# A graph network's first pass over the edges: the angles of a block move into a PSUM bank, the edge terms get one bank in place of two

## The chip, the cores and the metric

The kernel runs on one core of a Trainium2 chip. The metric is the device time of one execution in microseconds (us), the median over several runs. Engines are named as the profile names them: PE is TensorE (PEld its weight loads), DVE is VectorE, ACT is ScalarE, POOL is GpSimd, SP is SyncE, whose queue issues DMAs here. SBUF is the on-chip memory that all engines use; PSUM is the accumulator memory, 8 banks of 128 partitions x 512 float32, which TensorE writes and VectorE and ScalarE read and write.

## What is computed

A graph of 12,500 nodes with 128 features and 212,500 edges goes through an attention layer over the edges, a layer norm, two graph convolutions, and a second layer norm. The change lies in what is computed once for each edge before the attention:

```
rel_t     = last_update[src] - t
rel_t_enc = cos(rel_t[:, None] * time_w[None, :] + time_b)      # 32 numbers an edge
edge_attr = concatenate([rel_t_enc, msg], axis=-1)              # 32 + 64
e = edge_attr @ We                                              # 128 numbers an edge
k = k_all[src] + e
v = v_all[src] + e
```

Scores, softmax over each target node's edges, the weighted sum and the rest of the network follow, and none of it is touched.

## The kernel before

The program runs in stages, with a barrier of all engines between them: node tables, the **edge pass** (`edge_pass`, L389 to L899), the attention, a node stage, and twice a convolution and a node stage. Only the edge pass changes. It does two jobs side by side.

*The first job* makes the k and v rows of all edges. It goes over 104 blocks of 2048 edges (128 partitions x 16 columns). For block b:

- POOL gathers 16 times 128 rows of the node table (k, v and last_update of the source node) into `ring`, which has room for three blocks (L539). It starts block b once block b-3 has been stored (L535).
- VectorE makes the angles (`angles`, L844): `rel` (L846), `arg` = rel x time_w (L848), `arg` + time_b (L851). It waits there for the gathers of the block. ScalarE computes the whole number of cycles in two steps (`cycles`, L551, L553), VectorE takes them off in two steps (`reduced`, L855, L858, the second into `zz`), ScalarE takes the absolute value and the sine (`encode`, L559, L562), which lands in `rec` beside the 64 message numbers that SP has loaded (L506).
- The block is then worked in four quarters q = 0 to 3. TensorE turns four 128x96 pieces of `rec` (`turn`, L612) into a bank of `psT`, ScalarE copies that to `eaT` (`turned`, L547), TensorE multiplies by `we` into a bank of `psE` (`product`, four matmuls, L623), and VectorE adds the bank onto the k and the v half of the ring (`add`, L865). SP stores each quarter as it is added (L522).

`psT` and `psE` have two banks each, and quarter n (counted over all blocks, n = 4b + q) uses bank n % 2. A product waits until the add that last read its bank is done (`added`, L621).

*The second job* sorts the edges' keys for the later stages. It is cut into 415 units that are spread evenly over 510 places, five to a block, so most blocks have four units and one empty place. The commonest unit (`stage`, L735 and L736) is two VectorE instructions with a ScalarE copy (L584) in front. A "turn" of the sort is 16 TensorE transposes and has no VectorE instruction. Its data lies in a PSUM tensor of four banks, `psS`. With two banks of `psT` and two of `psE`, all eight are in use.

The order on each engine is written out by hand, and instructions run in that order. VectorE's, for block b, with `pieces(p)` for what lies in place p:

```
angles(b)   pieces(5b)   reduced(b)   pieces(5b+1)   pieces(5b+2)
add(b,0)   pieces(5b+3)   add(b,1)   pieces(5b+4)   add(b,2)   add(b,3)
```

TensorE's: `pieces(5b)`, `pieces(5b+1)`, turn 0, turn 1, product 0, `pieces(5b+2)`, turn 2, product 1, `pieces(5b+3)`, turn 3, product 2, `pieces(5b+4)`, product 3. So a VectorE unit may lie between add 0 and add 1 and between add 1 and add 2, and none ever lies between add 2 and add 3. Counted from the list of units: place 5b+4 holds a VectorE unit in 77 of the 104 blocks and none in 27; place 5b+3 holds none in 28.

Of the kernel before, what the change touches and what calls it, by code (L numbers as in the profile page):

```python
# [388 lines left out]
def edge_pass(nc, st, a, c, kd, ks, times, order, records, acc, kvtab, kvtab2, btab, nodes, breaks, breaks_back):  # L389
# [8 lines left out]
    def two(f, name, *more):  # L398
        return [f(f"{name}{k}", *more) for k in range(2)]
# [28 lines left out]
    rec = two(sb, "rec", [P, BC, ATT])  # L428
    eaT = two(sb, "eaT", [ATT, 4 * P])
    rel = sb("rel", [P, BC])  # L430
    arg = sb("arg", [P, BC, TDIM])
    cyc = sb("cyc", [P, BC, TDIM])
    zz = sb("zz", [P, BC, TDIM])
    buf = sb("buf", [P, 2 * SLOTS])
# [30 lines left out]
    def psum(name, width=512):  # L465
        return st.enter_context(nc.psum_tensor("e_" + name, [P, width], F32))

    psT, psE = two(psum, "psT"), two(psum, "psE")
    psS = psum("psS", 2048)
    keys = [kd, ks]  # L470

    small, ids_ready, consts = sem("small"), sem("ids_ready"), sem("consts")
# [69 lines left out]
    @block.scalar  # L542
    def _(act):
        def turned(q):
            act.wait_ge(ea_turned, q + 1)
            wait_used(act, e_ready, q - 1)
            nc.scalar.copy(eaT[q % 2][:], psT[q % 2][0:ATT, :]).then_inc(eaT_ready, 1)  # L547

        def cycles(b):
            act.wait_ge(angle_ready, b + 1)  # L550
            nc.scalar.activation(cyc[:], arg[:], ACT.Copy, bias=MAGIC, scale=INV_TWO_PI).then_inc(cyc_step, 1)  # L551
            act.wait_ge(cyc_step, b + 1)
            nc.scalar.activation(cyc[:], cyc[:], ACT.Copy, bias=-MAGIC, scale=1.0).then_inc(cyc_ready, 1)  # L553

        def encode(b):
            wait_used(act, ea_turned, 4 * (b - 1))
            act.wait_ge(zz_ready, b + 1)
            enc = rec[b % 2][:, :, MSG:ATT]
            nc.scalar.activation(enc, zz[:], ACT.Abs).then_inc(abs_ready, 1)  # L559
            act.wait_ge(abs_ready, b + 1)  # L560

            nc.scalar.activation(enc, enc, ACT.Sin, bias=c["half_pi"][:, 0:1], scale=-1.0).then_inc(enc_ready, 1)  # L562

        def unit(u):

            if units[u][0] == "mark":
                act.wait_ge(unit_done, vector_units[u + 1])
                act.dma_start(nodes[1:1 + P * SLOTS].rearrange("(p c) -> p c", c=SLOTS), node_now).then_inc(marked, 16)
                act.dma_start(nodes[0:1].rearrange("(o c) -> o c", o=1), c["half_pi"][0:1, 0:1]).then_inc(marked, 16)
                act.wait_ge(marked, 32)  # L570
                act.dma_start(node_before, nodes[0:P * SLOTS].rearrange("(p c) -> p c", c=SLOTS)).then_inc(before_in, 16)
            if units[u][0] == "break":
                act.wait_ge(unit_done, vector_units[u + 1])
                act.dma_start(breaks.rearrange("(p c) -> p c", c=SLOTS), node_now).then_inc(breaks_stored, 16)
                act.dma_start(breaks_back.rearrange("(p c) -> p c", c=SLOTS), node_before).then_inc(breaks_stored, 16)
            if following[u] not in STAGES:
                return
            nxt = units[u + 1]
            if units[u][0] == "turn":
                act.wait_ge(sort_turned, turns_done[u + 1])  # L580
                nc.scalar.copy(halves(X[stage_of[u + 1] % 2], nxt)[1], halves(psS[:], nxt)[1]).then_inc(sort_taken, 1)
            else:
                act.wait_ge(unit_done, vector_units[u + 1])
                nc.scalar.copy(halves(psS[:], nxt)[0], halves(X[stage_of[u + 1] % 2], nxt)[0]).then_inc(sort_taken, 1)  # L584

        def pieces(place):
            for u in here(place):
                unit(u)

        for b in range(BLOCKS):  # L590
            cycles(b)
            pieces(5 * b)
            encode(b)
            pieces(5 * b + 1)
            turned(4 * b)
            turned(4 * b + 1)
            pieces(5 * b + 2)
            turned(4 * b + 2)
            pieces(5 * b + 3)
            turned(4 * b + 3)  # L600
            pieces(5 * b + 4)

    @block.tensor
    def _(pe):
        def turn(b, q):
            if q == 0:
                pe.wait_ge(enc_ready, b + 1)
                pe.wait_ge(message_in[b % 2], message_count(b))
            n = 4 * b + q
            wait_used(pe, eaT_ready, n - 1)  # L610
            for j in range(4):
                m = nc.tensor.transpose(psT[n % 2][0:ATT, j * P:(j + 1) * P], rec[b % 2][:, 4 * q + j, :], c["ident"][:])  # L612
            m.then_inc(ea_turned, 1)

        def message_count(b):
            return 16 * (b // 2 + 1) + (16 if b == BLOCKS - 1 else 0)

        def product(b, q):
            n = 4 * b + q
            pe.wait_ge(eaT_ready, n + 1)  # L620
            wait_used(pe, added, n - 1)  # L621
            for j in range(4):
                m = nc.tensor.matmul(psE[n % 2][:, j * D:(j + 1) * D], eaT[n % 2][:, j * P:(j + 1) * P], we[:], start=True, stop=True)  # L623
            m.then_inc(e_ready, 1)

        def unit(u):
            kind, k, i = units[u]
            if kind == "count":
                pe.wait_ge(unit_done, vector_units[u + 1])
                h = hot[i % 2]  # L630
                for g in range(HCOLS // 8):
                    m = nc.tensor.matmul(psS[:, k * 512:k * 512 + 8 * HH], h[:, g, 0:HV, :].rearrange("p v c -> p (v c)"), h[:, g, HV:HV + HH, :].rearrange("p v c -> p (v c)"),
                                         start=i == 0 and g == 0, stop=True, skip_group_check=True)
                m.then_inc(counted, 1)
            elif kind == "spread":
                pe.wait_ge(unit_done, vector_units[u])
                nc.tensor.matmul(psS[:, 1024 + k * 512:1024 + k * 512 + HH * HV], c["ones"][:], rows_of[:].rearrange("p h v -> p (h v)"),
                                 start=True, stop=True).then_inc(spread, 1)
            elif kind == "turn":
                pe.wait_ge(unit_done, vector_units[u])  # L640
                x = X[stage_of[u] % 2]
                for h in range(TCH):
                    m = nc.tensor.transpose(psS[:, h * P:(h + 1) * P], x[:, h * P:(h + 1) * P], c["ident"][:])
                m.then_inc(sort_turned, 1)

        pe.wait_ge(small, 64)
        def pieces(place):
            for u in here(place):
                unit(u)

        for b in range(BLOCKS):
            pieces(5 * b)
            pieces(5 * b + 1)
            turn(b, 0)
            turn(b, 1)
            product(b, 0)
            pieces(5 * b + 2)
            turn(b, 2)
            product(b, 1)
            pieces(5 * b + 3)  # L660
            turn(b, 3)
            product(b, 2)
            pieces(5 * b + 4)
            product(b, 3)

    @block.vector
    def _(dve):
# [176 lines left out]
        def angles(b):  # L844
            dve.wait_ge(gathered[b % 3], 16 * BC * (b // 3 + 1))
            nc.vector.tensor_tensor(rel[:], ring[:, b % 3, :, KE], times[:, b * BC:(b + 1) * BC], ALU.subtract).then_inc(angle_step, 1)  # L846
            dve.wait_ge(angle_step, 3 * b + 1)
            nc.vector.tensor_tensor(arg[:], rel[:].unsqueeze(2).broadcast_to([P, BC, TDIM]),  # L848
                                    tw[:].unsqueeze(1).broadcast_to([P, BC, TDIM]), ALU.mult).then_inc(angle_step, 1)
            dve.wait_ge(angle_step, 3 * b + 2)  # L850
            nc.vector.tensor_tensor(arg[:], arg[:], tb[:].unsqueeze(1).broadcast_to([P, BC, TDIM]), ALU.add).then_inc(angle_ready, 1)  # L851

        def reduced(b):
            dve.wait_ge(cyc_ready, b + 1)
            nc.vector.scalar_tensor_tensor(arg[:], cyc[:], -TWO_PI_HI, arg[:], ALU.mult, ALU.add).then_inc(angle_step, 1)  # L855
            wait_used(dve, abs_ready, b)
            dve.wait_ge(angle_step, 3 * b + 3)
            nc.vector.scalar_tensor_tensor(zz[:], cyc[:], -TWO_PI_LO, arg[:], ALU.mult, ALU.add).then_inc(zz_ready, 1)  # L858

        def add(b, q):  # L860

            n = 4 * b + q
            at = ring[:, b % 3, 4 * q:4 * q + 4, 0:KE].rearrange("p c (t d) -> p c t d", t=2)
            dve.wait_ge(e_ready, n + 1)
            nc.vector.tensor_tensor(at, at, psE[n % 2][:].rearrange("p (c d) -> p c d", d=D).unsqueeze(2).broadcast_to([P, 4, 2, D]),  # L865
                                    ALU.add).then_inc(added, 1)

        for r in rec:
# [867 lines left out]
```

## Time and profile before

| what | value |
|---|---|
| median of 3 runs | 9597.03 us (9591.62 to 9612.82) |
| the profiled execution | 9587.86 us, span 9586.1 us |
| edge pass in its span | about 150 to 2351 us |
| attention, then node stages and convolutions | to about 4550 us, then to the end |
| busy shares of the span | PE 53%, DVE 72%, ACT 36%, POOL 70% |

A row of the profile names line, engine and operation, and out<-in by the program's names of tiles; then how often, the busy time and mean duration, and after a bar the idle time of the engine just before these instructions with what ended it. A row of the timeline gives start and duration in us; xN means that N instructions were merged in the row, and what stands in brackets is the idle time ahead of the first, with its releaser. The k and v ring is listed as `acc`, whose space it borrows.

### The profile page before, as it was taken

The numbers are of one execution on the slowest core, as the hardware profiler recorded it, in microseconds if no ns is written. First come the engines' busy times: TensorE is split into PE (matmuls) and PEld (weight loads), VectorE is DVE, ScalarE is ACT, GpSimd is POOL, SyncE is SP. The second block draws the span as 40 slices with busy tenths as digits, with TensorE's granted clock in tenths as the row PEclk, the third lists the DMA queues.
The fourth block names the chain that finished last, engine by engine and source line by source line (L and its number), as shares of the span: only waits on it lengthen the run. The fifth ranks groups of instructions, "written<-read, shape, count | busy, mean of one in ns | idle before, by whom it ended". The sixth has DMA issues, their size and how long they took to land. (4 is left out here: it accounts for less than half of the span.)

```text
span 9586.1 us, 150516 instructions
## 1 busy us (share of the span) xinstructions
PE 5081.0 (53%) x31508; PEld 4371.0 (46%) x31509; DVE 6944.8 (72%) x23201; ACT 3441.5 (36%) x10808; POOL 6746.3 (70%) x6988
## 2 busy tenths in 40 slices
PE   4444444544888888888744444444454444444441
PEld 4444433444777767776633333333343333333331
DVE  4887778777998998998666666666655666666666
ACT  1344434443988888888521111111121000000001
POOL 3777777776777777777157777777746777777773
PEclk8666666666999999999855555555565555555555
DMA  6777878776333333334322222222242222222224
GB/s 153 216 230 230 234 235 235 228 230 193 106 106 106 106 106 104 106 106 102 63 50 53 53 53 53 53 53 53 53 43 52 53 53 53 53 53 53 53 53 49
DMA packets 848531, 1013.74 MB, mean 106 GB/s; under 512 B 389819, under 2 KB 680215, under 8 KB 847866
## 3 DMA queue, kind: packets, MB, share of 16 engines
q0 software_dynamic: 276992, 682.58, 28.5%
q1 hardware_dynamic: 514633, 321.44, 11.4%
q10 hardware_dynamic: 56752, 7.85, 0.6%
q8 instruction: 75, 1.23, 0.1%
q14 instruction: 79, 0.64, 0.0%
HBM read 757.74 MB, written 253.64 MB: 106 GB/s over the span
## 5 line engine op out<-in xcount | busy, mean ns | idle before, releaser
L1620 POOL DMA_INDIRECT c_g<-ltab,c_rec x3520 | 3342.4, 950 | 1157.2 <-issue 987.8
L1653 PE MATMUL c_psA<-c_g,c_hot 128*128 128x128 f32 x7040 | 1822.1, 440 | 2670.1 <-DVE c_hot L1698 2670.1
L1653 PEld LDWEIGHTS c_psA<-c_g,c_hot 128*128 128x128 f32 x7040 | 1567.3, 328 | 2924.6 <-DVE acc L1695 2858.4
L1000 POOL DMA_INDIRECT a_g<-kvtab,a_row x1760 | 1688.3, 959 | 566.7 <-issue 464.2
L539 POOL DMA_INDIRECT acc<-kvtab,ks x1664 | 1672.1, 1005 | 506.8 <-issue 501.6
L1673 DVE SCALAR_TENSOR_TENSOR c_junk<-iota,c_rec,regA 128x128 f32<-128x128 f32 x3520 | 1030.9, 349 | 1056.2 <-DMA c_g<-ltab,c_rec 1055.6
L1628 ACT COPY c_rec<-records 128x8 f32 (+1 forms) x880 | 173.0, 197 | 3973.1 <-DVE c_hot L1698 3961.7
L1695 DVE TENSOR_TENSOR acc<-acc,c_psA 128x128 f32 x3520 | 991.1, 282 | 533.7 <-issue 499.8
L1698 DVE TENSOR_SCALAR c_hot<-iota,c_rec,c_gate 128x128 f32<-128x128 f32 x3520 | 1218.7, 347 | 0.0
L612 PE MATMUL e_psT<-ident,e_rec 128*96 128x128 f32 x1664 | 384.3, 393 | 948.0 <-ACT e_rec L562 948.0
L1043 ACT ACTIVATE a_wv<-a_g,a_wv 128x64 f32<-128x64 f32 x3520 | 881.6, 332 | 0.0
L612 PEld LDWEIGHTS e_psT<-ident,e_rec 128*96 128x96 f32 x1664 | 292.4, 185 | 978.5 <-ACT e_rec L562 968.2
L623 PE MATMUL e_psE<-e_we,e_eaT 96*128 96x128 f32 x3328 | 636.9, 354 | 143.5 <-ACT e_eaT L547 120.4
L865 DVE TENSOR_TENSOR acc<-acc,e_psE 128x1024 f32<-128x1024 f32 x416 | 498.3, 1216 | 253.9 <-PE e_psE L623 253.4
L1082 PE MATMUL a_psQ<-regA,a_hotT 128*128 x3520 | 515.2, 290 | 310.6 <-ACT a_hotT L1014 245.8
L623 PEld LDWEIGHTS e_psE<-e_we,e_eaT 96*128 96x128 f32 x3328 | 577.6, 261 | 199.7 <-ACT e_eaT L547 171.6
L1082 PEld LDWEIGHTS a_psQ<-regA,a_hotT 128*128 128x128 f32 x3520 | 438.8, 196 | 403.3 <-issue 402.1
L1113 PE MATMUL a_psA<-a_wv,a_hot 128*128 128x132 f32 x3520 | 525.8, 295 | 63.5 <-ACT a_wv L1043 61.3
L1161 DVE TENSOR_TENSOR_SCAN a_best<-a_cut,a_best,a_psS 34x512 f32<-34x512 f32 x440 | 554.8, 1261 | 0.0
L1113 PEld LDWEIGHTS a_psA<-a_wv,a_hot 128*128 128x128 f32 x3520 | 456.5, 201 | 144.0 <-DVE acc L1188 92.4
L584 ACT COPY e_psS<-e_buf 128x1024 f32<-128x1024 f32 x314 | 325.1, 1036 | 452.9 <-DVE e_buf L736 423.8
L735 DVE TENSOR_TENSOR e_buf<-e_psS,e_buf 128x1024 f32<-128x1024 f32 x328 | 400.2, 1220 | 76.0 <-ACT e_psS L584 58.0
(226 smaller groups left out, 8751.6 us busy)
## 6 DMA issues: line engine op xcount, KB each, us to landing
kvtab<-acc SPq DMA_DIRECT2D x416, 512.0 KB
c_g<-ltab,c_rec POOLq DMA_INDIRECT x3520
e_rec<-in_edge_attr SPq DMA_DIRECT2D x103, 512.0 KB
a_g<-kvtab,a_row POOLq DMA_INDIRECT x1760
acc<-kvtab,ks POOLq DMA_INDIRECT x1664
ltab<-s_trow SPq DMA_DIRECT2D x28, 451.5 KB, 4.0
kvtab<-n_kv SPq DMA_DIRECT2D x14, 899.5 KB, 4.8
a_cut<-breaks SPq DMA_DIRECT2D x440, 4.0 KB
```

The source lines that it names most:

```text
L539: nc.gpsimd.indirect_dma_start(out=ring[:, b % 3, j, :], out_offset=None, in_=kvtab, in_offset=bass.IndirectOffsetOnAxis(ks[:, at:at + 1]. ...
L612: m = nc.tensor.transpose(psT[n % 2][0:ATT, j * P:(j + 1) * P], rec[b % 2][:, 4 * q + j, :], c["ident"][:])
L623: m = nc.tensor.matmul(psE[n % 2][:, j * D:(j + 1) * D], eaT[n % 2][:, j * P:(j + 1) * P], we[:], start=True, stop=True)
L1000: nc.gpsimd.indirect_dma_start(out=g[r][:, j, :], out_offset=None, in_=kvtab2, in_offset=bass.IndirectOffsetOnAxis(row[r][:, j:j + 1].bitc ...
L1043: m = nc.scalar.activation(w[:, j, at:at + CH], g[r][:, j, D + h * CH:D + (h + 1) * CH], ACT.Copy, scale=w[:, j, at + CH:at + HW])
L1082: m = nc.tensor.matmul(psQ[:, j * D:(j + 1) * D], hotT[r % 2][:, j * P:(j + 1) * P], q_all[:, bass.ds(bs[j], 1), :].rearrange("p o d -> p ...
L1113: m = nc.tensor.matmul(sums(r, j), hot[r][:, j, :], wv[r % 2][:, j, 0:n], start=True, stop=True)
L1620: nc.gpsimd.indirect_dma_start(out=g[r][:, j, :], out_offset=None, in_=ltab, in_offset=bass.IndirectOffsetOnAxis(rec[r][:, j, 0:1].bitcast ...
L1653: m = nc.tensor.matmul(psA[r][:, j * D:(j + 1) * D], hot[r % 2][:, j, :], g[r][:, j, 0:D], start=True, stop=True)
L1673: m = nc.vector.scalar_tensor_tensor(junk[:, 4 * (r % 2) + j, :], c["iota"][:], rec[r][:, j, 1:2], s1, ALU.is_equal, ALU.mult, accum_out=z ...
L1695: nc.vector.tensor_tensor(at, at, psA[(r - 3) % 4][:, j * D:(j + 1) * D], ALU.add).then_inc(added, 1)
L1698: m = nc.vector.tensor_scalar(hot[p % 2][:, j, :], c["iota"][:], rec[p][:, j, 1:2], gate[p % 2][:, j:j + 1], ALU.is_equal, ALU.mult)
```

## The change

`arg` is no longer an SBUF tile. It becomes a view of a PSUM bank `psR`. As the eight banks are taken, `psE` gives one of its two banks for that, and all quarters use the one that is left. The wait in `product` becomes `added >= n` in place of `added >= n - 1`: a product may start only when the add of the quarter just before it has read the bank. Line L848 writes the bank from two SBUF inputs (`rel`, `tw`); L851, L855 and L858 have the bank as one of their two inputs; ScalarE's L551 reads it. No instruction is added, removed or moved on any engine; the order above stays as it is, and one more wait appears, on the product of quarter n = 1, where `added >= 0` needed none.

```
-    arg = sb("arg", [P, BC, TDIM])
...
-    psT, psE = two(psum, "psT"), two(psum, "psE")
+    psT, psE, psR = two(psum, "psT"), psum("psE"), psum("psR")
     psS = psum("psS", 2048)
+    arg = psR[:].rearrange("p (c t) -> p c t", t=TDIM)
...
         def product(b, q):
             n = 4 * b + q
             pe.wait_ge(eaT_ready, n + 1)
-            wait_used(pe, added, n - 1)
+            wait_used(pe, added, n)
             for j in range(4):
-                m = nc.tensor.matmul(psE[n % 2][:, j * D:(j + 1) * D], eaT[n % 2][:, j * P:(j + 1) * P], we[:], start=True, stop=True)
+                m = nc.tensor.matmul(psE[:, j * D:(j + 1) * D], eaT[n % 2][:, j * P:(j + 1) * P], we[:], start=True, stop=True)
             m.then_inc(e_ready, 1)
...
         def add(b, q):
...
             dve.wait_ge(e_ready, n + 1)
-            nc.vector.tensor_tensor(at, at, psE[n % 2][:].rearrange("p (c d) -> p c d", d=D).unsqueeze(2).broadcast_to([P, 4, 2, D]),
+            nc.vector.tensor_tensor(at, at, psE[:].rearrange("p (c d) -> p c d", d=D).unsqueeze(2).broadcast_to([P, 4, 2, D]),
                                     ALU.add).then_inc(added, 1)
```

In `cycles`, `angles` and `reduced`, `arg[:]` becomes `arg` and nothing else.

## Rows read from the trace of the kernel before

**Rows 1.** Groups by line, 160 to 2360 us (count, busy, mean ns, idle before).

```profile
L539 POOL DMA_INDIRECT acc<-kvtab,ks x1657 | 1665.3, 1005 | 504.8 <-issue 499.6 <-DMA kvtab<-acc 5.2
L865 DVE TENSOR_TENSOR acc<-acc,e_psE 128x1024 f32<-128x1024 f32 x416 | 498.3, 1216 | 253.9 <-PE e_psE L623 253.4
L846 DVE TENSOR_TENSOR e_rel<-acc,times 128x16 f32<-128x16 f32 x104 | 18.5, 178 | 90.0 <-DMA acc<-kvtab,ks 89.7
```

**Rows 2.** POOL's waits in that stretch: total us, times, longest.

```profile
POOL acc L539 <- DMA kvtab<-acc: 5.2, 17, 0.3
```

**Rows 3.** Stretches: PE, PEld, DVE, ACT, POOL busy, granted clock, DMA share, GB/s.

```profile
500.00:1000.00 500.00, 237.48 (x1321) 216.83 (x1322) 389.61 (x406) 208.34 (x285) 380.35 (x393) 0.65 0.79 231
1500.00:2000.00 500.00, 239.36 (x1322) 218.16 (x1321) 394.17 (x409) 206.83 (x284) 380.83 (x392) 0.66 0.80 232
```

**Rows 4.** Timeline (start, us, instruction, idle before): the first block's angles.

```profile
172.34 0.18 DVE L846 TENSOR_TENSOR e_rel<-acc,times 128x16 f32<-128x16 f32 x1 [17.39 <-DMA acc<-kvtab,ks]
```

**Rows 5.** Timeline of block 45, which has units in both places between adds.

```profile
1131.17 1.94 PE L612 MATMUL e_psT<-ident,e_rec 128*96 128x128 f32 x8 [8.97 <-ACT e_rec L562]
...
1133.52 2.08 PE L623 MATMUL e_psE<-e_we,e_eaT 96*128 96x128 f32 x8 [0.40 <-ACT e_eaT L547]
...
1135.39 1.06 PE L612 MATMUL e_psT<-ident,e_rec 128*96 128x128 f32 x4
...
1135.63 1.22 DVE L865 TENSOR_TENSOR acc<-acc,e_psE 128x1024 f32<-128x1024 f32 x1 [0.22 <-PE e_psE L623]
...
1136.24 1.91 PE L623 MATMUL e_psE<-e_we,e_eaT 96*128 96x128 f32 x8
...
1138.69 1.06 PE L623 MATMUL e_psE<-e_we,e_eaT 96*128 96x128 f32 x8
1139.04 1.21 DVE L865 TENSOR_TENSOR acc<-acc,e_psE 128x1024 f32<-128x1024 f32 x1
...
1140.73 1.16 PE L623 MATMUL e_psE<-e_we,e_eaT 96*128 96x128 f32 x8 [0.98 <-ACT e_eaT L547]
...
1142.54 2.34 DVE L865 TENSOR_TENSOR acc<-acc,e_psE 128x1024 f32<-128x1024 f32 x2
```

**Rows 6.** Timeline of block 57, whose place 5b+4 is empty.

```profile
1400.86 2.45 DVE L865 TENSOR_TENSOR acc<-acc,e_psE 128x1024 f32<-128x1024 f32 x2
...
1402.56 1.16 PE L623 MATMUL e_psE<-e_we,e_eaT 96*128 96x128 f32 x8 [0.51 <-ACT e_eaT L547]
1403.75 1.22 DVE L865 TENSOR_TENSOR acc<-acc,e_psE 128x1024 f32<-128x1024 f32 x1 [0.44 <-PE e_psE L623]
```

**Rows 7.** Timeline of block 40, whose place 5b+3 is empty: its second add.

```profile
1038.47 1.22 DVE L865 TENSOR_TENSOR acc<-acc,e_psE 128x1024 f32<-128x1024 f32 x1 [1.34 <-PE e_psE L623]
```

**Rows 8.** Timeline of block 101, where a product waits for an add.

```profile
2304.03 2.35 DVE L865 TENSOR_TENSOR acc<-acc,e_psE 128x1024 f32<-128x1024 f32 x2
...
2305.39 2.05 PE L623 MATMUL e_psE<-e_we,e_eaT 96*128 96x128 f32 x8 [7.26 <-DVE acc L865]
...
2307.48 1.22 DVE L865 TENSOR_TENSOR acc<-acc,e_psE 128x1024 f32<-128x1024 f32 x1 [1.10 <-PE e_psE L623]
```

**Rows 9.** Timeline of block 40: POOL's gathers beside the angles.

```profile
1025.70 1.47 POOL L539 DMA_INDIRECT acc<-kvtab,ks  x1 [0.30 <-issue]
...
1027.47 0.95 POOL L539 DMA_INDIRECT acc<-kvtab,ks  x1 [0.30 <-issue]
...
1028.72 1.22 POOL L539 DMA_INDIRECT acc<-kvtab,ks  x1 [0.30 <-issue]
```

**Rows 10.** Groups by line of the attention, VectorE, 2360 to 4550 us.

```profile
L1139 DVE TENSOR_TENSOR a_hot<-order,iota 128x512 f32<-128x512 f32 x434 | 297.3, 685 | 0.1
L1146 DVE TENSOR_TENSOR a_kk<-a_g,a_psQ 128x512 f32<-128x512 f32 x432 | 296.1, 685 | 61.5 <-DMA a_g<-kvtab,a_row 35.0 <-issue 10.9 <-PE a_psQ L1082 6.2
```

**Rows 11.** Groups by line, ScalarE, 160 to 2360 us.

```profile
L584 ACT COPY e_psS<-e_buf 128x1024 f32<-128x1024 f32 x314 | 325.1, 1036 | 452.9 <-DVE e_buf L736 423.8 <-DVE e_buf L751 18.2 <-DVE e_buf L732 9.3
L581 ACT COPY e_buf<-e_psS 128x1024 f32<-128x1024 f32 x28 | 28.5, 1016 | 61.3 <-PE e_psS L643 61.3
```

More of the change, by code:

```diff
@@ L430, in edge_pass @@
     rel = sb("rel", [P, BC])
-    arg = sb("arg", [P, BC, TDIM])
     cyc = sb("cyc", [P, BC, TDIM])
@@ L466, in psum @@
         return st.enter_context(nc.psum_tensor("e_" + name, [P, width], F32))
-    psT, psE = two(psum, "psT"), two(psum, "psE")
+    psT, psE, psR = two(psum, "psT"), psum("psE"), psum("psR")
     psS = psum("psS", 2048)
+    arg = psR[:].rearrange("p (c t) -> p c t", t=TDIM)
     keys = [kd, ks]
@@ L550, in cycles @@
             act.wait_ge(angle_ready, b + 1)
-            nc.scalar.activation(cyc[:], arg[:], ACT.Copy, bias=MAGIC, scale=INV_TWO_PI).then_inc(cyc_step, 1)
+            nc.scalar.activation(cyc[:], arg, ACT.Copy, bias=MAGIC, scale=INV_TWO_PI).then_inc(cyc_step, 1)
             act.wait_ge(cyc_step, b + 1)
@@ L620, in product @@
             pe.wait_ge(eaT_ready, n + 1)
-            wait_used(pe, added, n - 1)
+            wait_used(pe, added, n)
             for j in range(4):
-                m = nc.tensor.matmul(psE[n % 2][:, j * D:(j + 1) * D], eaT[n % 2][:, j * P:(j + 1) * P], we[:], start=True, stop=True)
+                m = nc.tensor.matmul(psE[:, j * D:(j + 1) * D], eaT[n % 2][:, j * P:(j + 1) * P], we[:], start=True, stop=True)
             m.then_inc(e_ready, 1)
@@ L847, in angles @@
             dve.wait_ge(angle_step, 3 * b + 1)
-            nc.vector.tensor_tensor(arg[:], rel[:].unsqueeze(2).broadcast_to([P, BC, TDIM]),
+            nc.vector.tensor_tensor(arg, rel[:].unsqueeze(2).broadcast_to([P, BC, TDIM]),
                                     tw[:].unsqueeze(1).broadcast_to([P, BC, TDIM]), ALU.mult).then_inc(angle_step, 1)
             dve.wait_ge(angle_step, 3 * b + 2)
-            nc.vector.tensor_tensor(arg[:], arg[:], tb[:].unsqueeze(1).broadcast_to([P, BC, TDIM]), ALU.add).then_inc(angle_ready, 1)
+            nc.vector.tensor_tensor(arg, arg, tb[:].unsqueeze(1).broadcast_to([P, BC, TDIM]), ALU.add).then_inc(angle_ready, 1)
         def reduced(b):
             dve.wait_ge(cyc_ready, b + 1)
-            nc.vector.scalar_tensor_tensor(arg[:], cyc[:], -TWO_PI_HI, arg[:], ALU.mult, ALU.add).then_inc(angle_step, 1)
+            nc.vector.scalar_tensor_tensor(arg, cyc[:], -TWO_PI_HI, arg, ALU.mult, ALU.add).then_inc(angle_step, 1)
             wait_used(dve, abs_ready, b)
             dve.wait_ge(angle_step, 3 * b + 3)
-            nc.vector.scalar_tensor_tensor(zz[:], cyc[:], -TWO_PI_LO, arg[:], ALU.mult, ALU.add).then_inc(zz_ready, 1)
+            nc.vector.scalar_tensor_tensor(zz[:], cyc[:], -TWO_PI_LO, arg, ALU.mult, ALU.add).then_inc(zz_ready, 1)
         def add(b, q):
@@ L864, in add @@
             dve.wait_ge(e_ready, n + 1)
-            nc.vector.tensor_tensor(at, at, psE[n % 2][:].rearrange("p (c d) -> p c d", d=D).unsqueeze(2).broadcast_to([P, 4, 2, D]),
+            nc.vector.tensor_tensor(at, at, psE[:].rearrange("p (c d) -> p c d", d=D).unsqueeze(2).broadcast_to([P, 4, 2, D]),
                                     ALU.add).then_inc(added, 1)
```

## The prediction

> **What bounds the kernel now.** The stages are cut apart by barriers, so only the edge pass can change, and I read it alone. First the groups by line of its stretch: POOL issues the gathers at 1.005 us each, and its idle time ahead of them, 504.8 us, is nearly all its own issue gap of 0.3 us [rows 1]. Its waits for a stored block come to 17 times, never above 0.3 us [rows 2]: the ring never holds it up. So POOL works without a pause through 1664 gathers, 1.005 + 0.304 = 1.31 us each, some 2179 us, which is the length of the pass but for the first block's start and the last block's end. POOL is the bound. VectorE is close behind. It is 78 to 79% busy [rows 3], but its instructions are a chain with ScalarE and TensorE in it, and what that chain has to spare is only the time that it waits for gathers: 89.7 us [rows 1], of which 17.4 us are the first block's, when nothing is there to work on [rows 4]. That leaves 72 us in 104 blocks, 0.7 us a block. If the change puts more than that into VectorE's chain, VectorE takes the bound over from POOL, and everything above it is paid in full.
>
> **What the change adds: the second bank.** With two banks the next product runs while VectorE adds the one before. In block 45 [rows 5] add 2 and add 3 stand together, 2.34 us for two of 1.22 (they overlap by 0.10), since product 3 was over at 1141.89, before add 2 began. With one bank product 3 may start only after add 2, and VectorE has nothing between add 2 and add 3. The hand-over is seen in block 101, where a product had to wait for an add [rows 8]: add 0 ends at 2304.03 + 1.22 = 2305.25, the product starts at 2305.39 and takes 2.05, the next add starts 0.04 after it. That is 0.14 + 2.05 + 0.04 = 2.23 us with TensorE at the lower of its two levels, 1.2 GHz; at 2.4 GHz, with the product of 1.16 us of rows 5 and rows 6, it is 1.34 us.
>
> Which level? In block 45 the products take 2.08 and 1.91 us, and 1.06 and 1.16 only from about 1138.6 on, after TensorE had worked since 1131.17 with one gap of 0.40 us near the start [rows 5]. The granted clock of 0.65 says that it is at the higher level about 30% of the time [rows 3]. The new wait puts a hole into that work: turn 2 ends at 1136.45, product 1 may no longer start at 1136.24 but after add 0, at 1136.85 + 0.14, so there is a pause of 0.5 us; a pause of 0.3 to 0.4 us follows before product 2, and one of over 2 us before product 3. I judge that the clock then mostly stays low, and take 2.23 us; the higher level is the other end.
>
> The sum, at the lower and in brackets at the higher level:
> - Product 3 in the 77 blocks with a unit in place 5b+4: from -0.10 to 2.23, so 2.33 x 77 = 179 us (1.44 x 77 = 111).
> - Products 2 and 3 in the 27 blocks without one: now 0.01 and 0.44 us of wait [rows 6], so 2.22 + 1.79 = 4.01 x 27 = 108 us (1.33 + 0.90, 60).
> - Product 1 in the 28 blocks with nothing in place 5b+3: now 1.34 us [rows 7], so 0.89 x 28 = 25 us (0).
> - Elsewhere a unit of the sort hides products 1 and 2: from the end of add 0 to add 1 it takes 1139.04 - 1136.85 = 2.19 us [rows 5], against 2.23. At 0.04 in some 150 places that is 6 us (0). If the sort's unit were not there, each would cost 2.23.
> - Some 14 blocks, at the start, between the two sorts and at the end, have longer waits before their adds already, as the 1.10 us of rows 8 shows: minus 1.4 x 14 = 20 us.
>
> Total 298 us (151). Behind the waiting product stand on TensorE the next turn of `rec` and, in 30 units, a turn of the sort; turn 3 comes some 0.6 us later, but ScalarE has its copy done before add 1 ends, and product 2 waits for add 1 anyway. SP stores each quarter as it is added, so stores come later with the adds and hold up POOL's block b+3, which then is no longer the bound: what it loses, VectorE doesn't wait for.
>
> **What the change adds and takes: the angles in PSUM.** VectorE's instructions with one input in PSUM take what those from SBUF alone take: 685 ns for L1146 and for L1139, both 128x512 [rows 10]. So the three that read `psR` cost nothing. A VectorE write into PSUM isn't in the trace; ScalarE's copy into PSUM takes 1036 ns and out of it 1016 [rows 11], so the bounds are plus and minus 0.02 us for three writes a block, 6 us either way, and I take 0. The Trainium skill (VectorE: DVE Perf Modes, section on the TRN2 errata) gives a VectorE instruction from PSUM 120 cycles beside 58 from SBUF; by that, three reads a block would cost an estimated 20 us more. The two rows of 685 ns speak against it here.
>
> POOL gains. In block 40 the gathers beside the angles take 1.47 and 1.22 us where others take 0.95 [rows 9]: VectorE's L848 and L851 run beside the first, L855 and L858 beside the second, all four with two SBUF inputs. In the steady stretch a gather takes 380.35 / 393 = 0.968 us [rows 3], 0.023 above 0.945, which is 0.37 us a block or 38 us over the pass. Three of the four instructions change their input, so some 28 us of POOL's time would go, while L848 still reads `rel` and `tw` from SBUF. But time saved on POOL counts only while POOL is the bound.
>
> **The balance.** VectorE's chain grows by 298 us and loses the 72 us of waiting for gathers: 226 us more (151 - 72 = 79 at the higher level). In blocks with a turn of the sort TensorE has 16 transposes more and may keep the higher level; for half of some 30 blocks I take off 0.9 us or more, 15 us in all. So 226 - 15 = 211 us on 9587.86 us, 9799 us for a profiled run. The median of the runs shown lies 9 us above that run, so the forecast for the median is 9808 us.
>
> **The rivals.**
> *The clock stays as it was.* If TensorE reaches the higher level as early as now, the sum is 151 us and the time 9597 + 79 = 9676 us. For it speaks that the level in block 45 outlasts the pause of 0.98 us ahead of product 3; against it the new pauses come before the level has risen. A mix of both lies between, around 9740.
> *POOL stays the bound.* If the hand-overs fell into time that VectorE's chain has to spare, POOL's relief would show: 9597 - 28 = 9569 us, faster by 0.3%. It decides at 0.7 us a block less POOL's own gain of 0.27, so at 0.4 us a block. Against it: even the shortest hand-over, 1.34 us, stands in every block between add 2 and add 3, with nothing of VectorE's order to fill it. The Trainium skill (SBUF — State Buffer, section on who interferes with whom) says that a VectorE instruction with two SBUF inputs contends with a GpSimd instruction that reads SBUF, and one with at most one SBUF input does not; by that rule alone the change is a gain. The trace agrees with it in the 1.47 and 1.22 us, but it sizes the gain at 28 us.
> *It is hidden anyway.* The chain grows by about the 72 us that it has to spare and the time stays at 9597. That would need 0.7 us a block, half of the shortest hand-over that the rows allow.
>
> **How the numbers follow.** About 0.2%, 19 us, is what a measurement of this kernel can tell from no change. Mostly the lower level: 9770 to 9860 us, chance 0.63, and 9808 in its middle. Mixed levels, 9700 to 9770: 0.17. The higher level, 9650 to 9700: 0.10. Dearer still, because the sort's turns or the copies of ScalarE come late as well: 0.03. POOL stays the bound, faster by over 0.2%: 0.04. Hidden, within 0.2%: 0.03. Slower by over 0.2% is then 0.93. The range takes in the first two cases and the bounds of the PSUM writes, and the upper part of the third: 9690 to 9870.
>
> **What would show it.** In the trace of the changed kernel add 2 and add 3 no longer stand together; before nearly every add 3 VectorE waits for `psE`, 2.2 us or 1.3, and its waits for `psE` grow from 253 us to about 550 (400 at the higher level). VectorE's waits for gathers fall from 90 us to little more than the first block's 17, and POOL waits for stored blocks by some 200 us in place of 5. The granted clock in the steady stretch falls from 0.65 towards 0.55. The gathers beside L851, L855 and L858 take 0.95 us, those beside L848 not. The edge pass ends near 2560 us in place of 2351, and the later stages are as long as now. If VectorE still waits for gathers in most blocks, the balance is wrong; if the hand-overs take 1.3 us, the clock is.

## The result, and the profile after

| | before | after |
|---|---|---|
| median, 5 runs each | 9593.06 us | 9812.64 us (9804.82 to 9816.58) |
| ratio | | 1.0228, 95% interval 1.0217 to 1.0240 |
| span of the profiled run | 9586.1 us | 9814.8 us |
| end of the last add of the edge pass | 2351.0 us | 2573.4 us |
| from there to the end | 7235.1 us | 7241.4 us |

The change makes the kernel 2.3% slower. Of the 228.7 us by which the profiled spans differ, 222.4 lie in the edge pass; the later stages, which the change doesn't touch, differ by 6.3 us.

The groups by line of the changed kernel, 160 to 2570 us, beside rows 1:

```profile
L539 POOL DMA_INDIRECT acc<-kvtab,ks x1657 | 1630.0, 984 | 743.6 <-issue 504.0 <-DMA kvtab<-acc 239.6
...
L865 DVE TENSOR_TENSOR acc<-acc,e_psE 128x1024 f32<-128x1024 f32 x415 | 505.9, 1219 | 538.1 <-PE e_psE L623 538.1
...
L846 DVE TENSOR_TENSOR e_rel<-acc,times 128x16 f32<-128x16 f32 x104 | 18.2, 175 | 18.5 <-DMA acc<-kvtab,ks 18.5
```

The adds are as long as they were, but VectorE waits 538 us for the edge bank in place of 253. It hardly waits for gathers any more: 18.5 us in place of 89.7, of which 17.4 are the first block's. POOL's gathers got shorter, 984 ns in place of 1005, and that didn't help, since POOL now has a wait that it hardly had before. The waits say how often (compare rows 2):

```profile
POOL acc L539 <- DMA kvtab<-acc: 239.6, 91, 5.6
```

In 91 cases POOL stood before a ring that had no room, because the adds and with them the stores came late. The bound has gone from POOL to VectorE's chain.

The hand-over itself, in block 45, the block of rows 5. Timeline of the changed kernel:

```profile
1229.36 1.06 PE L612 MATMUL e_psT<-ident,e_rec 128*96 128x128 f32 x4
...
1229.61 1.22 DVE L865 TENSOR_TENSOR acc<-acc,e_psE 128x1024 f32<-128x1024 f32 x1 [0.22 <-PE e_psE L623]
...
1230.97 2.05 PE L623 MATMUL e_psE<-e_we,e_eaT 96*128 96x128 f32 x8 [0.55 <-DVE acc L865]
...
1233.06 1.22 DVE L865 TENSOR_TENSOR acc<-acc,e_psE 128x1024 f32<-128x1024 f32 x1
...
1234.43 2.05 PE L623 MATMUL e_psE<-e_we,e_eaT 96*128 96x128 f32 x8 [0.55 <-DVE acc L865]
...
1236.52 1.22 DVE L865 TENSOR_TENSOR acc<-acc,e_psE 128x1024 f32<-128x1024 f32 x1
...
1237.88 2.05 PE L623 MATMUL e_psE<-e_we,e_eaT 96*128 96x128 f32 x8 [1.41 <-DVE acc L865]
...
1239.97 1.22 DVE L865 TENSOR_TENSOR acc<-acc,e_psE 128x1024 f32<-128x1024 f32 x1 [2.23 <-PE e_psE L623]
```

Each of the last three products now starts 0.14 us after an add. The sort's unit hides the first two from VectorE (no bracket at 1233.06 and 1236.52). The third is bare: add 2 ends at 1237.74, add 3 starts 2.23 us later. And each of these three products takes 2.05 us. TensorE now stands still for 0.55, 0.55 and 1.41 us ahead of them, in a block where it used to work without such pauses up to product 2; whether the pauses are the cause is tested below. The stretches show the lower level as the granted clock (the third number from the end), 0.55 and 0.53 beside 0.65 and 0.66 in rows 3:

```profile
500.00:1000.00 500.00, 255.95 (x1161) 220.84 (x1161) 357.59 (x372) 186.96 (x256) 332.48 (x349) 0.55 0.73 208
1500.00:2000.00 500.00, 266.24 (x1139) 228.07 (x1140) 364.49 (x373) 190.19 (x261) 336.01 (x355) 0.53 0.73 210
```

### The profile page after: what moved, and what is told of

Same layout as the page of the kernel before. It is cut to its first block and busy times, and to the rows that moved or that the text cites. A ratio compares the mean times of both kernels' runs of the same rounds, so it can differ in the third digit from the quotient of the medians.

```text
span 9814.8 us, 150517 instructions
## 1 busy us (share of the span) xinstructions
PE 5326.0 (54%) x31508; PEld 4532.5 (46%) x31509; DVE 6953.1 (71%) x23201; ACT 3438.2 (35%) x10808; POOL 6711.0 (68%) x6988
## 5 line engine op out<-in xcount | busy, mean ns | idle before, releaser
L539 POOL DMA_INDIRECT acc<-kvtab,ks x1664 | 1636.8, 984 | 745.6 <-issue 506.0
L623 PE MATMUL e_psE<-e_we,e_eaT 96*128 96x128 f32 x3328 | 801.3, 417 | 344.9 <-DVE acc L865 309.1
L623 PEld LDWEIGHTS e_psE<-e_we,e_eaT 96*128 96x128 f32 x3328 | 695.6, 309 | 476.7 <-issue 389.5
```

The costliest lines, as they stand in the source:

```text
L539: nc.gpsimd.indirect_dma_start(out=ring[:, b % 3, j, :], out_offset=None, in_=kvtab, in_offset=bass.IndirectOffsetOnAxis(ks[:, at:at + 1]. ...
L623: m = nc.tensor.matmul(psE[:, j * D:(j + 1) * D], eaT[n % 2][:, j * P:(j + 1) * P], we[:], start=True, stop=True)
```

## The experiments

All were built from the kernel before or the changed one, and each is compared with the kernel before on the same chip (its medians there: 9598.34 us for the first four, 9596.79 for the last three).

**One bank, without the rest.** The angles go back to SBUF; the edge terms keep one bank.

```
 (against the kernel before)
-    psT, psE = two(psum, "psT"), two(psum, "psE")
+    psT, psE = two(psum, "psT"), psum("psE")
...
-            wait_used(pe, added, n - 1)
+            wait_used(pe, added, n)
...
```

> One part of the change alone: one bank for the edge terms, the product waiting for the add before it, the angles in SBUF as before. Theory (the hand-over of the one bank puts about 2.23 us a block into VectorE's chain, three of four quarters at most, and the bound goes from POOL to VectorE): as slow as the whole change, 9800 to 9820 us, VectorE waiting some 540 us for the edge bank, granted clock about 0.55; the gathers back at about 1.005 us mean, which costs nothing as POOL is not the bound. Rival (the angles in PSUM are what costs, by slower accesses of VectorE and ScalarE): back near 9593 us.

Measured: 9822.95 us, ratio 1.0233 (1.0217 to 1.0249). Groups by line of this kernel:

```profile
L539 POOL DMA_INDIRECT acc<-kvtab,ks x1658 | 1658.3, 1000 | 718.1 <-issue 504.2 <-DMA kvtab<-acc 213.9
...
L865 DVE TENSOR_TENSOR acc<-acc,e_psE 128x1024 f32<-128x1024 f32 x415 | 506.1, 1219 | 536.1 <-PE e_psE L623 536.1
```

The whole loss is in this one edit. The ratio is that of the whole change within the intervals (the time is 3 us above the expected band), and the last add of the edge pass ends at 2572.6 us, beside 2573.4 for the whole change. The gathers are back at 1000 ns and that costs nothing: while VectorE is the bound, the shorter gathers are worth nothing.

**The angles in PSUM, without the rest.** Two edge banks as before. The angles lie in the odd one: from the last add of a block to the second product of the next nobody else needs it, and the waits that are there already keep them apart.

```
 (against the changed kernel)
-    psT, psE, psR = two(psum, "psT"), psum("psE"), psum("psR")
+    psT, psE = two(psum, "psT"), two(psum, "psE")
...
-    arg = psR[:].rearrange("p (c t) -> p c t", t=TDIM)
+    arg = psE[1][:].rearrange("p (c t) -> p c t", t=TDIM)
...
-            wait_used(pe, added, n)
+            wait_used(pe, added, n - 1)
...
```

> The other part alone: two banks for the edge terms as before, and the angles in the odd one of them, which is free from the last add of a block to the second product of the next. Theory: no hand-over, POOL stays the bound, and its gathers no longer lengthen beside three of the four angle instructions: 0.984 us mean in place of 1.005, 28 to 35 us off, 9558 to 9565 us. Rival (PSUM angles cost time): 9593 us or more.

Measured: 9573.42 us, 25 us less than before, ratio 0.9972 (0.9962 to 0.9982). Groups by line:

```profile
L539 POOL DMA_INDIRECT acc<-kvtab,ks x1657 | 1637.2, 988 | 504.8 <-issue 495.6 <-DMA kvtab<-acc 9.1
...
L865 DVE TENSOR_TENSOR acc<-acc,e_psE 128x1024 f32<-128x1024 f32 x416 | 498.2, 1216 | 252.3 <-PE e_psE L623 251.5
...
L846 DVE TENSOR_TENSOR e_rel<-acc,times 128x16 f32<-128x16 f32 x104 | 18.3, 176 | 67.0 <-DMA acc<-kvtab,ks 66.8
```

POOL still works nearly without a pause, 28.1 us less (1637.2 beside 1665.3 in rows 1), and the kernel gets nearly all of that. The time is 8 us above the expected band, of which 5 us are the higher median of the kernel before, 9598 in place of 9593. VectorE's waits for gathers shrink by 23 us: what POOL gains is taken from what the chain has to spare.

**The time differences in PSUM too.** L846 writes `rel` into the even edge bank and L848 reads it there, so that L848 too has one SBUF input.

```
 (against the kernel with the angles in the odd edge bank)
-    rel = sb("rel", [P, BC])
...
+    rel = psE[0][:, 0:BC]
...
+            wait_used(dve, added, 4 * b - 1)
-            nc.vector.tensor_tensor(rel[:], ring[:, b % 3, :, KE], ...
+            nc.vector.tensor_tensor(rel, ring[:, b % 3, :, KE], ...
...
-            nc.vector.tensor_tensor(arg, rel[:].unsqueeze(2)...
+            nc.vector.tensor_tensor(arg, rel.unsqueeze(2)...
...
```

> As the kernel with the angles in the odd edge bank, and the time differences (L846 writes them, L848 reads them) in the even one, so that L848 too has one SBUF input. Theory: the gathers beside L848 (1.2 us and more) fall to 0.95 as well, 5 to 10 us less than with the angles alone, 9550 to 9560 us. Rival (the gathers there are lengthened by something else than VectorE's two SBUF inputs): no change against it.

Measured: 9564.78 us, 33.6 us less than before, ratio 0.9963 (0.9949 to 0.9976): the fastest version of the study, ahead of both kernels, though 5 us above the expected band. Its gathers take 980 ns in the mean. The group of its gathers, and from its timeline a gather that runs beside the former L848 (now L849); in the changed kernel such a gather took 1.38 us (below):

```profile
L539 POOL DMA_INDIRECT acc<-kvtab,ks x1658 | 1625.5, 980 | 505.1 <-issue 497.2 <-DMA kvtab<-acc 7.9
...
1014.66 0.70 DVE L849 TENSOR_TENSOR e_psE<-e_psE,e_tw 128x512 f32<-128x512 f32 x1
1014.85 0.95 POOL L539 DMA_INDIRECT acc<-kvtab,ks  x1 [0.30 <-issue]
```

Its interval overlaps that of the version with the angles alone. That the last 8.6 us are a gain therefore rests on the trace as well, where POOL's gathers go from 1637.2 to 1625.5 us of busy time.

**The hand-over filled with work.** The changed kernel, with the next block's angles between the third and the fourth add.

```
 (against the changed kernel)
+        angles(0)
         for b in range(BLOCKS):
-            angles(b)
...
             add(b, 2)
+            if b + 1 < BLOCKS:
+                angles(b + 1)
             add(b, 3)
...
```

> The changed kernel with one step moved: VectorE does the next block's angles (L846, L848, L851, together 1.7 us) between the third and the fourth add, in the time of the hand-over. Theory: of the 2.23 us before the last add some 0.5 remain, 1.7 x 103 = 175 us come back, 9625 to 9650 us, and the wait for the edge bank falls from 540 to about 365 us. Rival (the time went elsewhere, to the clock's effect on other steps or to later stores): 9780 us or more.

Measured: 9647.14 us, ratio 1.0050 (1.0034 to 1.0065), 165 us below the changed kernel's median. Timeline of the end of a block in this kernel, from the angles of the next one to the last add:

```profile
1105.00 0.70 DVE L848 TENSOR_TENSOR e_psR<-e_rel,e_tw 128x512 f32<-128x512 f32 x1
1105.03 2.05 PE L623 MATMUL e_psE<-e_we,e_eaT 96*128 96x128 f32 x8 [1.41 <-DVE acc L865]
...
1105.74 0.70 DVE L851 TENSOR_TENSOR e_psR<-e_psR,e_tb 128x512 f32<-128x512 f32 x1
...
1107.11 1.22 DVE L865 TENSOR_TENSOR acc<-acc,e_psE 128x1024 f32<-128x1024 f32 x1 [0.68 <-PE e_psE L623]
```

The product runs while VectorE works on the angles, and 0.68 us of wait are left of 2.23. All waits for the edge bank fall from 538 to 377.5 us. So three quarters of the loss come back when the bare hand-over is covered, while the granted clock stays at 0.55 and 0.54 in the stretches of rows 3: that much was lost in the hand-over itself, and not where the lower clock lengthens other work.

**The pauses filled.** The changed kernel with idle transposes on TensorE where it would stand still, into a bank of `psT` whose copy is done. Their results are not used.

```
 (against the changed kernel, in product)
             pe.wait_ge(eaT_ready, n + 1)
+            if q == 0:
+                pass
+            elif q == 3:
+                fill(b, (n - 1) % 2, 6 if vector_in(5 * b + 4) else 4)
+            else:
+                fill(b, n % 2, 2)
             wait_used(pe, added, n)
...
```

`fill` issues that many transposes; `vector_in` says whether a place holds a VectorE unit.

> The changed kernel with idle transposes put on TensorE into the pauses that the new wait makes (2 ahead of the second and the third product, 4 to 6 ahead of the last), into the bank that turns the records, whose copy is done; their results are not used. Theory (the pauses keep TensorE at 1.2 GHz and the hand-over at 2.23 us): with the pauses filled the granted clock goes back to 0.65 or more, the product to 1.16 us, the hand-over to about 1.35 us, 9660 to 9700 us. If the clock stays at 0.55, the time stays at 9812 us or grows by up to 20 us, as a filler may delay a product by 0.1 to 0.2 us. Rival (the level has nothing to do with it): 9812 us whatever the clock.

Measured: 9707.73 us, ratio 1.0116 (1.0100 to 1.0131), 105 us below the changed kernel's median. The lines are shifted here: the product is L636, the add L878. Stretch and timeline of this kernel:

```profile
500.00:1000.00 500.00, 254.27 (x1433) 220.17 (x1433) 369.02 (x385) 195.53 (x269) 348.09 (x366) 0.69 0.75 216
```

```profile
1132.32 1.16 PE L636 MATMUL e_psE<-e_we,e_eaT 96*128 96x128 f32 x8 [0.87 <-DVE acc L878]
...
1133.52 1.22 DVE L878 TENSOR_TENSOR acc<-acc,e_psE 128x1024 f32<-128x1024 f32 x1 [1.25 <-PE e_psE L636]
...
1153.41 1.51 PE L636 MATMUL e_psE<-e_we,e_eaT 96*128 96x128 f32 x8 [1.69 <-DVE acc L878]
...
1154.96 1.22 DVE L878 TENSOR_TENSOR acc<-acc,e_psE 128x1024 f32<-128x1024 f32 x1 [1.61 <-PE e_psE L636]
```

With the pauses filled in part (0.87 us are left in the first row) the granted clock is 0.69, and where the product takes 1.16 us the hand-over is 1.25. It is not so in every block, as the product of 1.51 us shows: between add 2 and add 3 the hand-over is 1.2 to 1.35 us in 73 of the 104 blocks. The time came out 8 us above the expected band. So the pauses that the wait makes do hold TensorE at its lower level, and that level is worth about half of the loss: 9813 us at the lower, 9708 mostly at the higher, 9597 without the hand-over. The transposes shorten the pauses and add work at once, and no run parts these two.

**What VectorE's chain has to spare.** The kernel before with one, and with two, further VectorE instructions in each block behind the last add; their results are not used.

```
 (against the kernel before, the run with two; the other has 1 in place of 2)
+    spent = sb("spent", [P, 2, BC * TDIM])
...
             add(b, 3)
+            for k in range(2):
+                nc.vector.tensor_tensor(spent[:, k, :], psE[1][:], cyc[:].rearrange("p c t -> p (c t)"), ALU.mult)
```

> The kernel before with one VectorE instruction more in each block behind the last add (128x512, one input from PSUM and one from SBUF, result not used; 0.69 us, 0.62 net of the overlap with its neighbour). Theory (VectorE's chain has 72 us, 0.7 us a block, to spare behind POOL): nearly all of it is absorbed, 9593 to 9610 us, and VectorE's wait for gathers falls from 90 to 25 to 40 us. Rival (VectorE was the bound or as good as that): 9655 to 9665 us.

> The same with two such instructions, 1.3 us a block, 135 us in all. Theory: 72 us are absorbed and some 63 us show, 9645 to 9665 us, with hardly a wait for gathers beyond the first block's 17 us. Rival (VectorE was the bound): 9725 us or more. Other rival (the chain has far more to spare than its waits for gathers): below 9610 us.

Measured: with one 9601.67 us, ratio 1.0005 (0.9996 to 1.0014), no change; with two 9651.17 us, ratio 1.0057 (1.0044 to 1.0071). The wait for gathers (L847 here) with one,

```profile
L847 DVE TENSOR_TENSOR e_rel<-acc,times 128x16 f32<-128x16 f32 x104 | 17.9, 172 | 34.6 <-DMA acc<-kvtab,ks 34.6
```

and with two:

```profile
L901 DVE TENSOR_TENSOR e_spent<-e_psE,e_cyc 128x512 f32<-128x512 f32 x208 | 133.3, 682 | 0.0
...
L847 DVE TENSOR_TENSOR e_rel<-acc,times 128x16 f32<-128x16 f32 x104 | 17.8, 171 | 17.5 <-DMA acc<-kvtab,ks 17.4
```

With one, the waits for gathers fall from 89.7 to 34.6 us, by 55 of the instruction's 71 us (its overlap with its neighbours is in the 71), and the time stays within the noise. Of the two instructions' 133.3 us, 54 reach the time (9651.17 - 9596.79), and the waits are down to the first block's. So about 72 us (the waits that went) to 79 us (133.3 - 54) can be put into the chain for nothing and the rest is paid, as the balance had it.

## Why the prediction came out

*POOL is the bound, VectorE's chain has 72 us to spare.* Shown by the one and the two spare instructions: the first is free, the second is paid. After the change the waits for gathers are 18.5 us, so 89.7 - 18.5 = 71 us were taken up.

*The hand-over costs 2.23 us at the lower level.* It does: 2.23 in the row at 1239.97, and between add 2 and add 3 in 92 of the 104 blocks. At the higher level the filled pauses show 1.25 us, not the 1.34 of the forecast's other end. Summed over the trace's adds as the time from the end of one to the start of the next, the terms came to:

| term | forecast | measured |
|---|---|---|
| product 3, 77 blocks with a unit in place 5b+4 | 179 us | 168.2 + 1.7 = 170 us |
| products 2 and 3, 27 blocks without | 108 us | 62.1 + 62.0 - 12.9 - 16.2 = 95 us |
| product 1, 28 blocks with nothing in place 5b+3 | 25 us | 60.8 - 34.4 = 26 us |
| elsewhere, hidden by the sort | 6 us | 3 us |
| taken off for longer waits before, and for turns of the sort | -20 and -15 us | in the rows above |
| sum | 283 us | 295 us |

The measured rows already hold what was to be taken off. Before that the forecast's terms came to 318 us, so 23 us had to go, and it took off 35: the 14 blocks and the 1.4 us each of its last term stand in no row. For the 15 us for turns of the sort the trace shows some 10: 11 hand-overs take 1.31 us, and only 8 of them lie in blocks with a turn, in 6 of the 28 such blocks and not in half of them. Less the 71 us to spare the sum is 224 us, and the pass did end 222.4 us later. The medians differ by 219.6 us; the forecast had 211 above its baseline of 9597, and the baseline is 4 us lower with five runs. So 9808 came within 5 us of 9812.64 in part by chance, as half of its shortfall of 9 us was made up by a baseline that was too high.

*TensorE falls to its lower level.* Right in kind, shown by the filled pauses, and the weakest step as it was argued, since it was a judgement. Two pauses were mis-sized in it: in block 45 the one before product 2 is 0.55 us, not 0.3 to 0.4, and the one before product 3 is 1.41 us, not over 2.

*The sort's unit hides products 1 and 2.* It does, but for 0.04 us: 2.23 us of hand-over against 2.19 us of unit. In all these places together that is 3 us, of 6 forecast.

*Reading the angles in PSUM costs nothing; POOL gains 28 us that don't count.* The part alone gives 28.1 us of gather time and 25 us of time. The writes into PSUM, which the forecast put at nothing within 20 ns each, cost 4 to 8 ns (last section). Within the change the gathers lose 35 us (1665.3 to 1630.0) and the time nothing, as the one-bank kernel shows. Which gathers got shorter is seen in the timeline of the changed kernel:

```profile
1082.81 0.70 DVE L848 TENSOR_TENSOR e_psR<-e_rel,e_tw 128x512 f32<-128x512 f32 x1
1082.94 1.38 POOL L539 DMA_INDIRECT acc<-kvtab,ks  x1 [0.30 <-issue]
...
1086.42 0.69 DVE L855 SCALAR_TENSOR_TENSOR e_psR<-e_cyc,e_psR 128x512 f32<-128x512 f32 x1
...
1086.91 0.94 POOL L539 DMA_INDIRECT acc<-kvtab,ks  x1 [1.34 <-DMA kvtab<-acc]
1087.21 0.69 DVE L858 SCALAR_TENSOR_TENSOR e_zz<-e_cyc,e_psR 128x512 f32<-128x512 f32 x1
```

The gather beside L848, which still has two SBUF inputs, takes 1.38 us; the one beside L855 and L858, which now have one, takes 0.94 where rows 9 have 1.22. It is the inputs that count and not where the result goes: L848 writes into PSUM here and the gather is still long, L858 writes into SBUF and it is short. In the version that gives L848 one SBUF input as well, 3 of the 396 gathers whose first 0.95 us fall beside an angle instruction take over 1.0 us, where the kernel before has 146 of 352. The Trainium skill (SBUF — State Buffer, section on who interferes with whom) has the rule that fits: contention between two SBUF inputs on VectorE and a GpSimd instruction that reads SBUF. By that rule the change was a gain, and the trace agrees with the rule; it was the price of the bank, some ten times as large, that decided.

## What to carry to other kernels

Before a buffer is merged, look for the consumers that stand back to back with nothing between them: there the second buffer hides a whole producer, here 2.23 us in 92 of 104 blocks, and cover elsewhere says nothing of that place. Weigh it against what the chain has to spare, which is read as its waits for the engine that is the bound (72 us here), not as idle time in general (VectorE idles for a fifth of the pass). And before a bank is taken from somebody, ask when the banks stand empty: the odd edge bank was free exactly while the angles live, and using it there gives the gain without the price.

## What the runs showed of the hardware that was not expected

How much short pauses cost on TensorE: in block 45 it stood still for 0.55 us ahead of two of the four products and 1.41 us ahead of a third, the granted clock of the stretches went from 0.65 to 0.55 and from 0.66 to 0.53, and the two products of 1.06 and 1.16 us in rows 5 went to 2.05 each.

Operands in PSUM moved the angle instructions by a few nanoseconds only, in both directions. Groups by line of the kernel before:

```profile
L858 DVE SCALAR_TENSOR_TENSOR e_zz<-e_cyc,e_arg 128x512 f32<-128x512 f32 x104 | 72.2, 694 | 11.1 <-DVE e_arg L855 0.5
L851 DVE TENSOR_TENSOR e_arg<-e_arg,e_tb 128x512 f32<-128x512 f32 x104 | 72.2, 694 | 3.5
L848 DVE TENSOR_TENSOR e_arg<-e_rel,e_tw 128x512 f32<-128x512 f32 x104 | 72.0, 693 | 3.6
...
L551 ACT ACTIVATE e_cyc<-e_arg 128x512 f32<-128x512 f32 x104 | 65.5, 630 | 499.8 <-DVE e_arg L851 499.8
```

and of the changed one:

```profile
L848 DVE TENSOR_TENSOR e_psR<-e_rel,e_tw 128x512 f32<-128x512 f32 x104 | 73.0, 701 | 3.6
L851 DVE TENSOR_TENSOR e_psR<-e_psR,e_tb 128x512 f32<-128x512 f32 x104 | 72.7, 699 | 3.6
...
L858 DVE SCALAR_TENSOR_TENSOR e_zz<-e_cyc,e_psR 128x512 f32<-128x512 f32 x104 | 71.6, 688 | 11.1 <-DVE e_psR L855 0.5
...
L551 ACT ACTIVATE e_cyc<-e_psR 128x512 f32<-128x512 f32 x104 | 62.1, 597 | 660.5 <-DVE e_psR L851 660.5
```

The three instructions that write into PSUM take more, L848 and L851 8 and 5 ns and L855 (685 before, 689 after) 4 ns; the one that only reads from it (L858) takes 6 ns less, and ScalarE's reading copy 33 ns less. The Trainium skill (VectorE: DVE Perf Modes, section on the TRN2 errata) gives a VectorE instruction from PSUM 120 cycles where one from SBUF has 58. The trace doesn't agree: L858 takes 688 ns with an input in PSUM and 694 without, and the measurement decides.
